# A 30-step threshold search on VectorE, with part of its columns handed to ScalarE

### What is the reference?

```python
B, S, H = x.shape                      # 1, 10000, 512
bs = B * S
E = NUM_EXPERTS                        # 32
k = min(int(bs * C_CAP) // E, bs)      # 312
xf = x.reshape(bs, H)
h = xf @ W_router + b_router
Sm = jax.nn.softmax(h, axis=-1)
G_ek, idx_ek = jax.lax.top_k(Sm.T, k)  # per expert
tokens = xf[idx_ek]
```

### Which lines change?

The last 1,152 of the 2,560 columns go to ScalarE in each of the 30 steps: it takes the sign of (value - candidate + 0.5), with the row's sum in `sign_sum`. VectorE compares the first 1,408. TensorE multiplies `sign_sum` by half of the expert matrix and `count` by the matrix itself, in one accumulation; the compared bound becomes `K - SHARE`, as half a sum of signs is the count less half the number of elements. VectorE keeps the negated candidate (`below`) for ScalarE beside the candidate, and announces it with a semaphore of its own.

```diff
--- before.py
+++ after.py
@@ -1065,6 +1065,8 @@
     J = TT // Q
     BITS, HALF = 30, 16
     TOP = 1 << HALF
+    CUT = 11 * P
+    SHARE = Q * (J * P - CUT) // 2
     G = 4
     flat = probs[:, :, :].rearrange("p t e -> p (t e)")
     with Phase(nc, "choose") as ph:
@@ -1080,6 +1082,11 @@
         best = ph.sb("best", [P, 2])
         cand = ph.sb("cand", [P, 1])
         base = ph.sb("base", [P, 1])
+        below = ph.sb("below", [P, 1])
+        below_base = ph.sb("below_base", [P, 1])
+        half_expert = ph.sb("half_expert", [P, Q, X])
+        signs = ph.sb("signs", [P, J * P - CUT], BF16)
+        sign_sum = ph.sb("sign_sum", [P, 1])
         keep = ph.sb("keep", [P, 1])
         both = ph.sb("both", [P, 2])
         bound = ph.sb("bound", [P, X])
@@ -1097,6 +1104,7 @@
         summed, summed_sb, prefixed, marked, marks_pe, marks_sb, stored, final = (
             ph.sem(n) for n in ("summed", "summed_sb", "prefixed", "marked", "marks_pe", "marks_sb", "stored",
                                 "final"))
+        set_bound, signed = ph.sem("set_bound"), ph.sem("signed")
         block = ph.block()
         assert J % G == 0 and TT * X % 512 == 0
         W = TT * X // 512
@@ -1112,9 +1120,14 @@
                 mm.then_inc(turned_pe, 1)
 
             def total(b, j):
+                last = isinstance(b, int) and b == BITS
+                if not last:
+                    at_least(pe, signed, b, 0)
+                    pe.matmul(psC[:, 0:1], half_expert[:, :, :].rearrange("p q e -> p (q e)"), sign_sum[:, :],
+                              start=True, stop=False)
                 at_least(pe, tried, b, 0)
                 pe.matmul(psC[:, 0:1], same_expert[:, :, :].rearrange("p q e -> p (q e)"), count[:, :],
-                          start=True, stop=True).then_inc(totalled, 1)
+                          start=last, stop=True).then_inc(totalled, 1)
             tiles(pe, BITS + 1, [(0, total)])
             for k in range(2):
                 pe.wait_ge(ready, 1)
@@ -1148,6 +1161,12 @@
                 act.wait_ge(turned_pe, k + 1)
                 act.copy(turned[:, k * G:(k + 1) * G, :].rearrange("p j l -> p (j l)"), psB[:, k % 2, :])\
                     .then_inc(turned_sb, 1)
+            for b in range(BITS):
+                act.wait_ge(set_bound, b + 1)
+                if b >= 1:
+                    act.wait_ge(totalled, b)
+                act.activation(signs[:, :], (upper if b < BITS - HALF else inside)[:, CUT:], ACT.Sign, bias=below[:, :],
+                               accum_out=sign_sum[:, :]).then_inc(signed, 1)
             for n in range(2):
                 act.wait_ge(summed, n + 1)
                 for k in range(W):
@@ -1175,8 +1194,9 @@
             init = Chain(v, setup)
             init(v.tensor_reduce(peers[:, :], g.ident[:, :].rearrange("p (q e) -> p e q", e=X), AX.X, ALU.add))
             init(v.tensor_copy(same_expert[:, :, :], peers[:, :].unsqueeze(1).to_broadcast([P, Q, X])))
+            init(v.tensor_scalar(half_expert[:, :, :], same_expert[:, :, :], 0.5, None, ALU.mult))
             v.wait_ge(turned_sb, J // G)
-            chain = Chain(v, step_done, 3)
+            chain = Chain(v, step_done, 5)
             values = turned[:, :, :].rearrange("p j l -> p (j l)")
             halves = values.bitcast(U16)
             init(v.tensor_copy(upper[:, :], values.bitcast(I16)[:, 1::2]))
@@ -1184,14 +1204,22 @@
             def search(part, found, first, bits):
 
                 init(v.memset(cand[:, :], float(1 << (bits - 1))))
+                init(v.memset(below[:, :], 0.5 - float(1 << (bits - 1))))
+                v.sem_inc(set_bound, 1)
                 for b in range(bits):
                     n, bit = first + b, float(1 << (bits - 1 - b))
                     chain.at(n)
-                    v.tensor_scalar(out[:, :], part[:, :], cand[:, :], 0.0, ALU.is_ge, ALU.add,
+                    v.tensor_scalar(out[:, 0:CUT], part[:, 0:CUT], cand[:, :], 0.0, ALU.is_ge, ALU.add,
                                     accum_out=count[:, :]).then_inc(tried, 1)
-                    chain.go(v.tensor_single_scalar(base[:, :], cand[:, :], -bit if b == bits - 1 else -bit / 2, ALU.add))
+                    step = bit if b == bits - 1 else bit / 2
+                    chain.go(v.tensor_single_scalar(base[:, :], cand[:, :], -step, ALU.add))
+                    chain.go(v.tensor_single_scalar(below_base[:, :], below[:, :], step, ALU.add))
                     v.wait_ge(totalled, n + 1)
-                    chain(v.tensor_scalar(keep[:, :], psC[:, 0:1], float(K), bit, ALU.is_ge, ALU.mult))
+                    chain(v.tensor_scalar(keep[:, :], psC[:, 0:1], float(K - SHARE), bit, ALU.is_ge, ALU.mult))
+                    chain.go(v.tensor_tensor(below[:, :], below_base[:, :], keep[:, :], ALU.subtract))
+                    if b < bits - 1:
+                        v.wait_ge(step_done, 5 * n + 4)
+                        v.sem_inc(set_bound, 1)
                     chain(v.tensor_tensor(cand[:, :], base[:, :], keep[:, :], ALU.add))
                     chain.end()
                 init(v.tensor_copy(best[:, found:found + 1], cand[:, :]))
```

### Where does the old version spend its time?

How to read it: one execution, slowest core, us unless ns; L and a number is a source line. 1 busy time by engine, 2 the same in 40 slices (tenths; PEclk the granted TensorE clock), 3 DMA queues, 4 the chain that set the end, 5 groups by cost and what they waited for, 6 DMA issues and landing times. The chain is left out here.

```text
span 3929.4 us, 61612 instructions
## 1 busy us (share of the span) xinstructions
PE 3238.0 (82%) x18274; PEld 2735.7 (70%) x18275; DVE 2492.0 (63%) x5781; ACT 1346.3 (34%) x2520; POOL 1235.9 (31%) x1606
## 2 busy tenths in 40 slices
PE   6845889997774117999999999999779992969999
PEld 1213667776773107999999999999658882857766
DVE  7855877645676874545445444544278886957776
ACT  4633655421111004444444444444211111114443
POOL 4752532223551002232332322322123320025552
PEclk9977999997555558999999999999889995989999
DMA  4313323335993015544444445444221211146663
GB/s 154 101 25 106 106 91 123 102 123 182 302 304 114 0 22 143 143 104 137 140 99 134 117 126 142 106 132 112 50 87 53 59 43 42 64 121 147 158 158 103
DMA packets 250358, 449.57 MB, mean 114 GB/s; under 512 B 65632, under 2 KB 71073, under 8 KB 249591
## 3 DMA queue, kind: packets, MB, share of 16 engines
q1 hardware_dynamic: 176425, 280.66, 21.8%
q0 software_dynamic: 62368, 145.38, 17.0%
q10 hardware_dynamic: 11318, 20.54, 1.4%
HBM read 319.38 MB, written 126.83 MB: 114 GB/s over the span
## 5 line engine op out<-in xcount | busy, mean ns | idle before, releaser
L1432 PE MATMUL experts_psU<-experts_x_hi,experts_up_hi 128*128 128x312 f32 (+1 forms) x1408 | 442.1, 314 | 21.7 <-issue 15.3
L1461 PE MATMUL experts_psY<-experts_hid_hi,experts_dn_hi 128*128 128x312 f32 (+1 forms) x1408 | 439.3, 312 | 0.0
L1433 PE MATMUL experts_psU<-experts_x_lo,experts_up_hi 128*128 128x312 f32 (+1 forms) x1408 | 435.9, 310 | 0.0
L1434 PE MATMUL experts_psU<-experts_x_hi,experts_up_lo 128*128 128x312 f32 (+1 forms) x1408 | 434.8, 309 | 0.0
L1462 PE MATMUL experts_psY<-experts_hid_lo,experts_dn_hi 128*128 128x312 f32 (+1 forms) x1408 | 431.6, 307 | 0.0
L1463 PE MATMUL experts_psY<-experts_hid_hi,experts_dn_lo 128*128 128x312 f32 (+1 forms) x1408 | 430.1, 305 | 0.0
L1391 POOL DMA_INDIRECT experts_xg<-xn,experts_token_i x96 | 123.2, 1283 | 664.3 <-DVE experts_token_i L1558 644.7
L1597 DVE TENSOR_TENSOR experts_hid_lo<-experts_hid,experts_hid_hi 128x312 fp32r<-128x312 f32 (+1 forms) x352 | 161.3, 480 | 250.7 <-ACT experts_hid L1524 250.7
L1522 ACT ACTIVATE experts_hid_hi<-experts_psU,experts_bup 128x312 fp32r<-128x312 f32 (+1 forms) x352 | 183.3, 521 | 319.2 <-PE experts_psU L1434 317.4
L1432 PEld LDWEIGHTS experts_psU<-experts_x_hi,experts_up_hi 128*128 128x128 f32 (+1 forms) x1408 | 264.4, 188 | 23.2 <-issue 20.5
L1589 DVE TENSOR_TENSOR experts_dn_lo<-experts_dn_raw,experts_dn_hi 128x1536 fp32r<-128x1536 f32 (+1 forms) x128 | 207.9, 1624 | 98.3 <-ACT experts_dn_hi L1500 98.2
(11 more groups left out here) (402 smaller groups left out, 8117.8 us busy)
## 6 DMA issues: line engine op xcount, KB each, us to landing
experts_dn_raw<-in_L_ffn_W_down SPq DMA_DIRECT2D x96, 768.0 KB, 4.6
conv<-gcn_diff SPq DMA_DIRECT2D x120, 256.0 KB, 2.9
experts_up_raw<-in_L_ffn_W_up SPq DMA_DIRECT2D x32, 682.5 KB, 8.5
index_xt<-in_x SPq DMA_DIRECT2D x78, 256.0 KB, 2.7
route_xt<-in_x SPq DMA_DIRECT2D x78, 256.0 KB, 5.0
x<-route_xt SPq DMA_DIRECT2D x78, 256.0 KB, 4.5
xn<-route_xn ACTq DMA_DIRECT2D x78, 256.0 KB, 4.7
two_xt<-x SPq DMA_DIRECT2D x78, 256.0 KB, 2.8
```

Of the source, the lines that this page charges most:

```text
L1432: pe.matmul(acc, up_hi[:, c, cols], x_hi[:, c, :], start=(c == 0), stop=False)
L1433: pe.matmul(acc, up_hi[:, c, cols], x_lo[:, c, :], start=False, stop=False)
L1434: mm = pe.matmul(acc, up_lo[:, c, cols], x_hi[:, c, :], start=False, stop=(c == C - 1))
L1461: pe.matmul(acc, dn_hi[0:w, m, cols], hid_hi[0:w, m, :], start=(m == 0), stop=False)
```

### How long did it take before?

| What | Value |
|---|---|
| Time, median of three runs | 3928.65 us (3926.93 to 3931.28) |
| Profiled execution, its own time | 3931.07 us |
| Span of its profile | 3929.4 us |
| Busy: TensorE / VectorE / ScalarE / GpSimd | 3238.0 / 2492.0 / 1346.3 / 1235.9 us |
| First candidate set to last candidate of the search | 1248.18 to 1373.16 us |
| Comparisons of the search (line 1190) | 30, mean 2879 ns |
| ScalarE busy from 1248 to 1378 us | 0.00 us |
| TensorE clock granted there | 0.50 to 0.51 of full speed |

### Faster or slower?

New time over old: 0.994, so faster.

| What | Before | After |
|---|---|---|
| Median time | 3927.79 us (4 runs, 3922.99 to 3931.28) | 3906.08 us (4 runs, 3903.52 to 3906.87) |
| Profiled execution, its own time | 3931.07 us | 3906.87 us |
| Span of its profile | 3929.4 us | 3905.1 us |
| Busy: TensorE / VectorE / ScalarE / GpSimd | 3238.0 / 2492.0 / 1346.3 / 1235.9 us | 3254.1 / 2462.7 / 1388.0 / 1235.2 us |
| First comparison to last `keep` of the search | 1248.27 to 1372.81 us, 124.5 us | 1247.08 to 1344.83 us, 97.8 us |

The kernel is 21.7 us faster, by 0.6%: the ratio of the times is 0.994, with a 95% interval of 0.9925 to 0.9955. The forecast was 3906 us. On the median before, that interval is a saving of 17.7 to 29.5 us.

What follows compares the result with a forecast made beforehand. The search was taken as one serial chain paced by VectorE: 3.95 - 1.20 + 0.30 + 0.10 = 3.15 us a step, 24 us over thirty, lowered to 22.5 us for a slower ScalarE, giving 3906 us, between 3900 and 3915.

Steps and rivals of the forecast that it cites:

- What bounds the search: Search: one serial chain of comparison, product and two small VectorE operations; 3.95 us a step, 118.5 us for thirty.
- The shorter comparison: VectorE's comparison in each search step: 1,152 columns fewer at 1.04 ns each save 1.20 us, leaving 1.68 us.
- ScalarE's part: Signs of 1,152 columns in each step: about 1.16 us plus some 0.2 us for the sum, ending before VectorE.
- The reserve of 1.5 us: Allowance over the thirty steps for a ScalarE operation slower than its floating-point relatives; saving cut from 24 to 22.5 us.
- The price of the negated candidate: Between `keep` and the candidate in each step: 0.19 us for `below`, about 0.1 us for its announcement.
- The queue on TensorE: Second product, 0.59 us a step, mostly hidden between ScalarE's and VectorE's ends; 0.1 us queueing allowed; without it, 27 us saved.
- Both products in series: Search steps if ScalarE ends with VectorE: both TensorE products run one after the other, saving about 13 us; no chance given.
- The sum: Search step from 3.95 to 3.15 us; thirty steps save 24 us, forecast as 22.5 us for a possibly slower ScalarE.
- two reserves: In the search: 0.1 us a step for TensorE queueing, and the cut from 24 to 22.5 us for slow ScalarE.
- The way to the other side: Sign reloads ScalarE's table every step, 1.28 us: step about 4.5 us, kernel 3945 us; chance of slower overall 0.02.

### Why was the prediction right, and where it wasn't?

The main cause is the shorter comparison on a chain that nothing overlaps. With the comparison cut from 2,560 to 1,408 columns and nothing added (the other columns are left out of the count, so it takes other rows), a step of the search fell from 3.955 to 2.75 us and the kernel by 34.9 us. With everything added and nothing cut, a step rose to 4.26 us and the kernel by 11.8 us. The changed kernel has both, 3.06 us a step: 0.90 us less in nearly all of the thirty, 26.8 us in the search, 21.7 us in the medians. The forecast was 3906 us; the measurement is 3906.08 us. That closeness is partly luck, as the steps show.

- **What bounds the search.** The forecast had one serial chain: comparison, product, `keep`, candidate. Right. All 26.8 us come from it, and the kernels with 1.20 us less and 0.31 us more in a step moved by about thirty times that.
- **The shorter comparison.** Forecast 1.20 us less, from two lengths of the same kind of operation; measured 1.679 us for 1,408 columns against 2.879 us. Right to the hundredth.
- **ScalarE's part.** Forecast 1.16 us and some 0.2 us for the sum; measured 1.254 and 0.186 us, so the operation was forecast 0.09 us too short. That changed nothing: ScalarE started 0.25 us ahead of the comparison and stayed off the path. The page "ScalarE: Activation LUTs" of the Trainium skill (What ACT_TABLE_LOAD costs) says that an operation whose bias is a tile of one column per partition takes about 280 ns and 0.833 ns a column; for 1,152 columns that is an estimate of 1.24 us, and the trace agrees with 1.254 us. The reserve of 1.5 us that the forecast held back for a slow ScalarE wasn't needed.
- **The price of the negated candidate.** Forecast 0.19 us for the operation and 0.1 us for the announcement; measured 0.31 us together, but divided wrongly. The operation costs 0.07 us: that is the distance from it to the candidate in the last step, where nothing is announced. The wait for its completion and the separate announcement cost the other 0.24 us; only both together were taken away. With the announcement tied to the operation's own completion, 0.31 became 0.08 us and a step 2.83 us. By the forecast's division that edit would have left 2.96 us. On such pairs the Trainium skill's page "VectorE: DVE Perf Modes" (Two Vector instructions with no wait between them) says that a held instruction starts only when every earlier Vector instruction has finished, and what holds one there is the quadrants of its tiles. Nothing holds the pair above by that rule, as all its tiles start at partition 0, and the trace agrees: 0.07 us between two starts where each takes 0.15 to 0.16 us.
- **The queue on TensorE.** This is the term that was mis-sized: 0.1 us a step, 3 us in all; measured zero. The count's product starts 0.06 us behind the end of the comparison, as before. Queued products start 0.45 us apart, and here they were 0.59 us apart, so 0.14 us were to spare. The term would have been about right one notch on: with 1,280 columns on VectorE the comparison is 0.13 us shorter and the step 0.06 us, as about 0.07 us goes to the queue. With 1,024 the step is 3.21 us, longer than with 1,408, as ScalarE and its product now come last.
- **Both products in series.** For ScalarE ending together with VectorE the forecast put the saving at about 13 us. Its own 0.59 us for a product, thirty times, takes 17.7 us from the 27 us that it gave for no queue, which leaves 9 us; the 0.45 us measured between queued products makes it 13.5 us. So the number is near what the runs would give, but not by its own working. No run has that case at 1,408 columns.
- **The sum.** Thirty steps were put at 24 us and cut to 22.5 us by the reserve. The search gave 26.8 us. In the profiled executions 1.2 us more were gained ahead of the search, and from the last `keep` to the end 3.7 us were lost (2556.6 to 2560.3 us), which leaves 24.3 us. The medians show 21.7 us, as the profiled execution of the kernel before was 3.3 us above its median and that of the changed kernel 0.8 us. The forecast took the rest of the program as unchanged; two reserves that weren't needed, some 4.5 us, met most of this difference of 5 us. That is the luck in it.
- **The way to the other side.** A table load in every step would have made the kernel slower. ScalarE's rows of the search hold no table load, and the whole program has four before and after. The Trainium skill's page "ScalarE: Activation LUTs" (Table sets: the hidden batching unit) has cheap functions in every set; if the sign is one of them, it needs no load behind the copies, and the trace agrees, with none in the 30 steps.

Are the 3.7 us behind the search a consequence of it? Some 2 us can be seen at the start of the experts' products: in their first 12 us 54 matrix products started before and 40 after, at a mean granted clock of 0.86 and 0.64 of full speed, and the 54th started 12.0 and 14.0 us behind the first. From there to the 160th both kernels took 15.2 us. These lines are the 12 us from the first of these products on, of the kernel before, the changed one, the one with everything added and nothing cut, and the one with the announcement taken off the chain. Columns: the stretch, its length, busy us and count of TensorE's products, its weight loads, VectorE, ScalarE and GpSimd, then TensorE's granted clock, the transfers' share and GB/s.

```profile
1494.80:1506.80 12.00, 9.48 (x54) 9.22 (x55) 6.73 (x19) 7.04 (x11) 1.53 (x2) 0.86 0.63 205
```

```profile
1467.30:1479.30 12.00, 9.83 (x40) 9.57 (x41) 6.24 (x18) 6.24 (x9) 1.07 (x2) 0.64 0.67 202
```

```profile
1506.00:1518.00 12.00, 9.96 (x42) 9.71 (x43) 6.25 (x18) 6.42 (x9) 1.37 (x2) 0.66 0.63 208
```

```profile
1457.80:1469.80 12.00, 9.45 (x52) 9.19 (x53) 6.73 (x19) 6.84 (x10) 1.34 (x2) 0.85 0.64 210
```

The mean clock follows no length of the search: the kernel with the longest search has 0.66, one of the shortest has 0.85. Its two levels are 1.2 and 2.4 GHz, and in all seven profiles it was at the lower one through the search (0.50 to 0.51 of full speed). What differs is what it did behind the first products. In the kernel before it was 0.50 in the first 2 us, 0.68 in the next two, and at full speed from there. In the changed kernel it was 0.50, 0.50, 0.70 and 1.00 in stretches of 2 us. In the last of these no product ran; then the clock was 0.66 and 0.50, and 0.99 only from 12 us on.

This isn't the whole of the difference. From the last `keep` to the end the seven profiles have 2556.6 us (before), 2560.3 (after), 2560.7 (added only), 2558.6 (cut only), 2560.4 and 2561.0 (border at 1,280 and at 1,024), 2557.0 (announcement moved). Both kernels with a moved border have the high clock at the start of the experts' products (0.87 and 0.84) and yet a long rest, and the one with the cut alone has the low clock (0.64) and a rest of 2558.6 us. So a difference of 2 to 4 us there comes and goes from kernel to kernel, and the clock accounts for a part of it in some. That it is chance is argued from one profile of each of the seven, not shown.

### What carries over to other kernels?

On a serial chain of small steps, price each step from one operation's start to the next one's, at two lengths of the operation, and the sum holds to about a hundredth of a microsecond here. Handing part of a comparison to an idle engine pays by the columns taken away, less what its operand puts between the last decision and the next start; take waits and announcements off that stretch first (0.24 us a step here, against 0.07 us for the operation itself). Where two engines' parts meet on a third, move the border until both paths end together. The shortest step of the three borders was at 1,280 columns, where the second product already waited a little (3.00 us, against 3.06 at 1,408 and 3.21 at 1,024), and the medians of the first two can't be told apart.

### What did the runs show of the hardware?

- Two small VectorE operations start 0.07 us apart without a wait between them, 0.19 us apart with one, and 0.31 us apart with a wait and a separate announcement. By these distances the announcement adds some 0.12 us to the wait, more than the 0.07 us of the operation that it announces; it wasn't tried apart from the wait.
- Two one-column fp32 products on one bank, each of two passes and 0.59 us long by the rows, start 0.45 us apart when queued, at the clock of 0.50 (1.2 GHz) that this stretch had. So the busy time of 0.59 us isn't the time by which the second is delayed.
- ScalarE's sum took a read-out of 0.186 us behind the operation, VectorE's 0.08 us, and the product on the sum followed 0.05 us behind the former.
- In the first 12 us of the experts' products, which are the same in all seven kernels, 40 to 43 products started in three of them, at a mean granted clock of 0.64 to 0.66, and 50 to 54 in the other four, at 0.84 to 0.87. The 54th product started 13.7 to 14.0 us behind the first in the former and 12.0 to 12.4 us in the latter.
